# Gate stage of a decoder layer: x turned unrounded, rounded where it leaves PSUM

## The chip, the cores and the metric

The kernel runs on one core of a Trainium2 chip. The metric is the device time of one execution in microseconds (us); lower is better. A core has five engines that run their own instruction queues and meet only at semaphores: TensorE (PE, with its weight loads as PEld), VectorE (DVE), ScalarE (ACT), GpSimd (POOL) and SyncE (SP), which here only issues DMAs. On-chip memory is SBUF; PE writes its results into PSUM, from where ACT and DVE fetch them.

## The reference

One decoder layer over 16 x 512 tokens of width 512: self-attention with a running memory, layer norm, cross-attention, layer norm, a quantised feed-forward block, layer norm. The change lies in the feed-forward block, and in the first two lines of it that count here:

```python
def act_qdq(x):                       # 16-bit rounding, one scale for the whole tensor
    scale = jnp.maximum(jnp.max(jnp.abs(x)) / 32767.0, 1e-12)
    return jnp.clip(jnp.round(x / scale), -32768.0, 32767.0) * scale

x = act_qdq(x)
gate = act_qdq(x @ lpbq_dequant(w_gate).T)     # w_gate: 1536 x 512, 4-bit blocks of 32
...
```

So x needs the maximum over all 8192 x 512 values before it can be rounded, and the matmul needs x turned, with the 512 features on the partitions.

## The kernel before, in words

The kernel is a row of stages, one behind the other: self-attention, cross-attention, gate, up, product maximum, down. A stage is a block in which every engine has its own program, and all engines meet at its end; so a stage that ends earlier moves all the later ones forward.

The change is in `gate_stage`. It works in 16 blocks b of 512 tokens, and in each block over 12 slices j of 128 gate columns. The main work is line 1281: for each slice 4 x 3 matmuls of 128x512 (x and the weights are each split into a high and a low part in a reduced float type, and three of the four products are summed). ACT moves the finished slice from PSUM to SBUF with the scale xs[:, 1:2] (line 1328), and DVE takes two maxima of it (lines 1401 and 1402).

How x gets to the matmul, before the change, for block b:

- SP loads 512 x 512 floats of x into `x_in` (`load_x`, line 1214).
- ACT rounds them into the 16-bit tile `x_int`, multiplying with 1/scale, xs[:, 2:3] (`round_x`, line 1294).
- DVE writes these integers back over `x_in` as floats (`float_x`, line 1345).
- PE turns `x_in` in 16 transposes of 128x128, four for each of the four feature groups k (`transposes`, line 1255), into a PSUM tile `turn` with two halves; the group after next waits until ACT has moved the half.
- ACT moves each group to the 16-bit tile `xt_int` (`move`, line 1300), then makes the high part of all four (`high`, line 1304), and DVE the low part (`low`, line 1349). SP also stores `xt_int` to HBM for the up stage.

In block b the rounding of block b + 1 stands in ACT's program at j = 1, the conversion in DVE's at j = 2, the transposes and moves at j = 4 to 7, the high part at j = 8 and the low part at j = 9. Block 0's x is prepared ahead of the loops.

The weights take a way of their own: DVE quantises a slice of 128 rows w in five operations (`quantise`, lines 1359 to 1371), PE turns it (`turn_w`, line 1263), ACT makes the high part (`high_w`, line 1309) and DVE the low part (`low_w`, line 1376). During block 0 this runs slice by slice ahead of the matmuls; in blocks 1 to 12 one slice for the up stage is done in each block.

The start of the stage is ordered by hand. DVE: the maximum per partition, `quantise(0)`, `quantise(1)`, `low_w(0)`, then the scale xs from the maximum that POOL has spread over the partitions, then `float_x(0)` and `low(0)`. PE: `turn_w(0)`, the four groups of block 0, and then the loop, which waits for `low(0)` before anything else. ACT: `high_w(0)`, the wait for xs, `round_x(0)`, four moves, `high(0)`.

Of the kernel before, what the change touches and what calls it, by code (L numbers as in the profile page):

```python
# [11 lines left out]
I16 = mybir.dt.int16  # L12
# [4 lines left out]
ACT = mybir.ActivationFunctionType  # L17
# [3 lines left out]
P = 128  # L21
D = 512
# [14 lines left out]
def wait(eng, sem, value):  # L37

    if not isinstance(value, int) or value > 0:
        eng.wait_ge(sem, value)  # L40
# [1132 lines left out]
def gate_stage(nc, ident, x_top, x2, gate, xt_kept, w_gate, w_up, wg_hi, wg_lo, wu_hi, wu_lo, xt_hi, xt_lo, xs, gate_top, gate_max, NBLK):  # L1173

    K = D // P
# [3 lines left out]
    with ExitStack() as ctx:  # L1179
        def sb(name, shape, dt=F32):  # L1180
            return ctx.enter_context(nc.sbuf_tensor("ga_" + name, shape, dt))

        def sem(name):
            return nc.alloc_semaphore("ga_" + name)

        x_in = sb("x_in", [P, 4, D])
        x_int = sb("x_int", [P, 4, D], I16)
        xt_int = sb("xt_int", [P, 2, K, TB], I16)
        stage = sb("stage", [P, NG, 4, TB])
        part, total = sb("part", [P, 1]), sb("total", [P, 1])  # L1190
# [3 lines left out]
        turn = ctx.enter_context(nc.psum_tensor("ga_turn", [P, 2, TB], F32))  # L1194
        w_psum = ctx.enter_context(nc.psum_tensor("ga_w_psum", [P, 2, D], F32))
        reduced, everywhere, xs_done = sem("reduced"), sem("everywhere"), sem("xs_done")
        x_loaded, x_rounded, x_ready = sem("x_loaded"), sem("x_rounded"), sem("x_ready")
        turned, moved, hi_done, lo_done = sem("turned"), sem("moved"), sem("hi_done"), sem("lo_done")
        products, evacuated, topped = sem("products"), sem("evacuated"), sem("topped")
        stored = [sem(f"stored{s}") for s in range(NG)]  # L1200
# [6 lines left out]
        def weight(w):  # L1207
            return (w_gate, wg_hi, wg_lo, w) if w < J else (w_up, wu_hi, wu_lo, w - J)
# [37 lines left out]
        @block.tensor  # L1246
        def _(pe):
            def transposes(b, k):
                n = b * K + k
                if k == 0:  # L1250
                    pe.wait_ge(x_ready, b + 1)
                if n >= 2:
                    pe.wait_ge(moved, n - 1)
                for t in range(4):
                    last = nc.tensor.transpose(turn[:, k % 2, t * P:(t + 1) * P], x_in[:, t, k * P:(k + 1) * P], ident[:, :])
                last.then_inc(turned, 1)

            def turn_w(w):
                pe.wait_ge(w_dequant, w + 1)
                if w >= 2:  # L1260
                    pe.wait_ge(w_lo_done, w - 1)
                for k in range(K):
                    last = nc.tensor.transpose(w_psum[:, w % 2, k * P:(k + 1) * P], w_deq[:, w % 2, k * P:(k + 1) * P], ident[:, :])
                last.then_inc(w_turned, 1)

            turn_w(0)
            for k in range(K):
                transposes(0, k)
            for b in range(NBLK):
                pe.wait_ge(lo_done, b + 1)  # L1270
                for j in range(J):
                    n = b * J + j
                    if b == 0 and j + 1 < J:
                        turn_w(j + 1)
                    if b == 0:
                        pe.wait_ge(w_lo_done, j + 1)
                    if n >= 4:
                        pe.wait_ge(evacuated, n - 3)
                    for k in range(K):
                        for m, (w, x) in enumerate(((wg_hi, xt_hi[b % 2]), (wg_hi, xt_lo[b % 2]), (wg_lo, xt_hi[b % 2]))):  # L1280
                            mm = nc.tensor.matmul(acc[:, n % 4, :], w[:, k, j * P:(j + 1) * P], x[:, k, :],  # L1281
                                                  start=(k == 0 and m == 0), stop=(k == K - 1 and m == 2))
                    mm.then_inc(products, 1)
                    if j in (4, 5, 6, 7) and b + 1 < NBLK:
                        transposes(b + 1, j - 4)
                    if j == 8 and 1 <= b <= J:
                        turn_w(J + b - 1)

        @block.scalar
        def _(act):  # L1290
            def round_x(b):
                act.wait_ge(x_loaded, b * 16 + 16)
                wait(act, x_ready, b)
                nc.scalar.activation(x_int[:, :, :], x_in[:, :, :], ACT.Copy, scale=xs[:, 2:3]).then_inc(x_rounded, 1)

            def move(b, k):
                act.wait_ge(turned, b * K + k + 1)
                if b >= 2 and k == 0:
                    act.wait_ge(x_stored[b % 2], b // 2 * 16)
                nc.scalar.activation(xt_int[:, b % 2, k, :], turn[:, k % 2, :], ACT.Copy).then_inc(moved, 1)  # L1300

            def high(b):
                act.wait_ge(moved, b * K + K)
                nc.scalar.activation(xt_hi[b % 2][:, :, :], xt_int[:, b % 2, :, :], ACT.Copy).then_inc(hi_done, 1)

            def high_w(w):
                src, hi, lo, r = weight(w)
                act.wait_ge(w_turned, w + 1)
                nc.scalar.activation(hi[:, :, r * P:(r + 1) * P], w_psum[:, w % 2, :].rearrange("p (k m) -> p k m", k=K), ACT.Copy).then_inc(w_hi_done, 1)

            high_w(0)
            act.wait_ge(xs_done, 3)
            round_x(0)
            for k in range(K):
                move(0, k)
            high(0)
            for b in range(NBLK):
                more = b + 1 < NBLK
                for j in range(J):
                    n = b * J + j  # L1320
                    if b == 0 and j + 1 < J:
                        high_w(j + 1)
                    if j == 1 and more:
                        round_x(b + 1)
                    act.wait_ge(products, n + 1)
                    if b >= 1 and j % 4 == 0:
                        act.wait_ge(stored[j // 4], b * 16)
                    nc.scalar.activation(stage[:, j // 4, j % 4, :], acc[:, n % 4, :], ACT.Copy, scale=xs[:, 1:2]).then_inc(evacuated, 1)  # L1328
                    if j in (4, 5, 6, 7) and more:
                        move(b + 1, j - 4)  # L1330
                    if j == 8 and more:
                        high(b + 1)
                    if j == 9 and 1 <= b <= J:
                        high_w(J + b - 1)
# [5 lines left out]

        @block.vector
        def _(dve):
            def float_x(b):
                dve.wait_ge(x_rounded, b + 1)
                nc.vector.tensor_copy(x_in[:, :, :], x_int[:, :, :]).then_inc(x_ready, 1)

            def low(b):
                dve.wait_ge(hi_done, b + 1)
                nc.vector.tensor_tensor(xt_lo[b % 2][:, :, :], xt_int[:, b % 2, :, :], xt_hi[b % 2][:, :, :], ALU.subtract).then_inc(lo_done, 1)
# [23 lines left out]
            def low_w(w):  # L1373
                src, hi, lo, r = weight(w)
                dve.wait_ge(w_hi_done, w + 1)
                nc.vector.tensor_tensor(lo[:, :, r * P:(r + 1) * P], w_psum[:, w % 2, :].rearrange("p (k m) -> p k m", k=K),  # L1376
                                        hi[:, :, r * P:(r + 1) * P], ALU.subtract).then_inc(w_lo_done, 1)
# [7 lines left out]
            nc.vector.tensor_scalar(xs[:, 1:2], total[:, :], 1.0 / QMAX, 1e-12, ALU.mult, ALU.max).then_inc(xs_done, 1)  # L1385
            dve.wait_ge(xs_done, 2)
            nc.vector.reciprocal(xs[:, 2:3], xs[:, 1:2]).then_inc(xs_done, 1)
            float_x(0)
            low(0)
            for b in range(NBLK):  # L1390
                more = b + 1 < NBLK
                for j in range(J):
                    n = b * J + j
                    if b == 0 and j + 1 < J:
                        low_w(j + 1)
                    if b == 0 and j + 2 < J:
                        quantise(j + 2)
                    if j == 2 and more:
                        float_x(b + 1)
                    dve.wait_ge(evacuated, n + 1)  # L1400
                    nc.vector.tensor_reduce(gate_max[:, n:n + 1], stage[:, j // 4, j % 4, :], AX, ALU.max)  # L1401
                    nc.vector.tensor_reduce(gate_top[:, n:n + 1], stage[:, j // 4, j % 4, :], AX, ALU.max,
                                            apply_absolute_value=True).then_inc(topped, 1)
                    if j == 5 and 1 <= b <= J:
                        quantise(J + b - 1)
                    if j == 9 and more:
                        low(b + 1)
                    if j == 10 and 1 <= b <= J:
                        low_w(J + b - 1)
# [694 lines left out]
```

## Time and profile before

| What | Value |
|---|---|
| Runs (three) | 4042.78, 4045.0, 4047.38 us; median 4045.0 |
| Profiled execution | 4045.03 us, its span 4043.2 us |
| PE busy over the span | 3642.2 us (90%) |
| DVE, ACT, POOL busy | 2678.8, 1637.9 and 759.4 us (66%, 41%, 19%) |
| Line 1281, three groups of 768 matmuls | 308.2, 302.3 and 301.4 us busy |
| Gate stage in the span | about 2150 to 2753 us |

The shares are averages over stages with different limits. PE's busy time counts matmuls that overlap; what a change is worth is read from the stage that it is in, from the waits of the engine that sets the pace there, and from the order of events where that engine stands still.

### The profile page before, as it was taken

What the parts mean: (1) busy time and instruction counts of PE and PEld (TensorE: products, weight loads), DVE (VectorE), ACT (ScalarE), POOL (GpSimd) and SP (SyncE); (2) the same over time, 40 slices, a digit from 0 to 9 for tenths busy, and PEclk for the clock granted to TensorE, in tenths of its full rate; (3) what the DMA queues carried; (4) which work ended last, traced back from release to release, by engine and by line L of the source; (5) the groups of instructions that cost most, each with busy time, mean ns of one, the idle gap of its engine ahead of it and who ended that gap; (6) DMA issues with size and microseconds to landing.
All of it is one profiled execution on the core that took longest, in us unless ns stands there. A gap on an engine that the chain in (4) does not pass through costs nothing. (4 is left out here: it accounts for less than half of the span.)

```text
span 4043.2 us, 88974 instructions
## 1 busy us (share of the span) xinstructions
PE 3642.2 (90%) x37648; PEld 2925.5 (72%) x37648; DVE 2678.8 (66%) x4597; ACT 1637.9 (41%) x1937; POOL 759.4 (19%) x599
## 2 busy tenths in 40 slices
PE   6999999999999599999996999999999950299999
PEld 5777777777777477777774888887888840288887
DVE  3777777777767467666776666655666657666666
ACT  3333333333322233333332344435888865433332
POOL 1333333333323111111110000001211200022222
PEclk9999999999999799999997999999999975699999
DMA  2111111111110222222213333335888879755552
GB/s 79 39 39 50 39 39 39 50 39 39 39 39 29 93 62 73 70 69 74 78 59 107 127 149 148 136 130 224 311 306 308 301 311 417 316 206 215 209 206 76
DMA packets 165176, 539.87 MB, mean 134 GB/s; under 512 B 31328, under 2 KB 31328, under 8 KB 136416
## 3 DMA queue, kind: packets, MB, share of 16 engines
q1 hardware_dynamic: 164832, 534.85, 35.9%
q8 instruction: 268, 4.39, 0.4%
q14 instruction: 76, 0.62, 0.0%
HBM read 325.08 MB, written 209.72 MB: 132 GB/s over the span
## 5 line engine op out<-in xcount | busy, mean ns | idle before, releaser
L1901 PE MATMUL dn_acc<-ffn_wd_hi,dn_o_hi 128*128 128x512 f32 x768 | 299.9, 390 | 53.7 <-DVE dn_o_lo L1930 53.7
L1281 PE MATMUL ga_acc<-ffn_xt_hi,ffn_wg_hi 128*128 128x512 f32 x768 | 308.2, 401 | 0.6 <-DVE ffn_wg_lo L1376 0.6
L1528 PE MATMUL up_acc<-ffn_xt_hi,ffn_wu_hi 128*128 128x512 f32 x768 | 300.1, 391 | 6.8 <-PEq L1179 6.8
L522 POOL TENSOR_SCALAR_AFFINE_SELECT a_p_t<-a_p_t 128x1024 f32<-128x1024 f32 x128 | 198.7, 1574 | 558.1 <-ACT a_p_t L448 558.1
L1281 PE MATMUL ga_acc<-ffn_xt_hi,ffn_wg_lo 128*128 128x512 f32 x768 | 302.3, 394 | 0.0
L1281 PE MATMUL ga_acc<-ffn_xt_lo,ffn_wg_hi 128*128 128x512 f32 x768 | 301.4, 392 | 0.0
L1528 PE MATMUL up_acc<-ffn_xt_lo,ffn_wu_hi 128*128 128x512 f32 x768 | 299.8, 390 | 0.0
L1528 PE MATMUL up_acc<-ffn_xt_hi,ffn_wu_lo 128*128 128x512 f32 x768 | 299.8, 390 | 0.0
L1901 PE MATMUL dn_acc<-ffn_wd_lo,dn_o_hi 128*128 128x512 f32 x768 | 299.5, 390 | 0.0
L1901 PE MATMUL dn_acc<-ffn_wd_hi,dn_o_lo 128*128 128x512 f32 x768 | 299.5, 390 | 0.0
L1401 DVE TENSOR_REDUCE ffn_gate_max<-ga_stage 128x1 f32<-128x512 f32 x192 | 131.4, 685 | 214.9 <-ACT ga_stage L1328 214.9
L1328 ACT ACTIVATE ga_stage<-ga_acc,ffn_xs 128x512 f32<-128x512 f32 x192 | 132.2, 688 | 342.1 <-PE ga_acc L1281 340.0
L1890 ACT ACTIVATE dn_o_hi<-dn_p_int 128x1536 fp32r<-128x1536 int16 x64 | 95.4, 1491 | 340.2 <-PE dn_acc L1901 334.7
L534 POOL TENSOR_TENSOR a_att<-a_att,a_m_out 64x512 f32<-64x512 f32 x128 | 164.5, 1285 | 341.9 <-DVE a_att L641 336.9
L1652 DVE TENSOR_REDUCE ffn_up_top<-up_stage 128x1 f32<-128x512 f32 x192 | 126.0, 680 | 122.1 <-ACT up_stage L1581 122.1
L1901 PEld LDWEIGHTS dn_acc<-ffn_wd_hi,dn_o_hi 128*128 128x128 f32 x768 | 144.7, 188 | 84.1 <-DVE dn_o_lo L1930 54.1
L1913 POOL TENSOR_TENSOR dn_rstd<-dn_var,dn_half 128x1 f32<-128x1 f32 x64 | 124.6, 1947 | 412.6 <-DVE dn_var L1944 412.6
L1086 DVE TENSOR_REDUCE x_top<-x_score 128x4 f32<-128x308 f32 x128 | 55.3, 473 | 188.7 <-PE x_score L899 188.6
L1603 POOL TENSOR_SCALAR up_g_int<-up_g_in,ffn_ms 128x2048 int16<-128x2048 f32 x48 | 104.5, 2177 | 388.1 <-DMA up_g_in<-gate 375.3
L1528 PEld LDWEIGHTS up_acc<-ffn_xt_hi,ffn_wu_hi 128*128 128x128 f32 x768 | 144.8, 189 | 37.3 <-issue 7.2
L448 ACT ACTIVATE a_p_t<-a_score 64x1024 f32<-64x1024 f32 x128 | 130.9, 1023 | 94.1 <-PE a_score L331 92.5
L1281 PEld LDWEIGHTS ga_acc<-ffn_xt_hi,ffn_wg_lo 128*128 128x128 f32 x768 | 145.2, 189 | 31.1
(271 smaller groups left out, 9527.4 us busy)
## 6 DMA issues: line engine op xcount, KB each, us to landing
gate<-ga_stage SPq DMA_DIRECT2D x48, 1024.0 KB, 3.9
up_g_in<-gate SPq DMA_DIRECT2D x48, 1024.0 KB, 8.1
up<-up_stage SPq DMA_DIRECT2D x48, 1024.0 KB, 3.9
ffn_u_in<-up SPq DMA_DIRECT2D x48, 1024.0 KB, 19.5
ffn_u_in<-up SPq DMA_DIRECT2D x14, 3072.0 KB, 10.9
silu<-up_h_int SPq DMA_DIRECT2D x48, 512.0 KB, 4.9
silu_abs<-up_h_abs SPq DMA_DIRECT2D x48, 512.0 KB, 6.2
pt_h_abs<-silu_abs SPq DMA_DIRECT2D x48, 512.0 KB, 19.6
```

Of the source, the lines that this page charges most:

```text
L448: nc.scalar.activation(p_t[rows, g, :, :], score[rows, :, K * S:2 * K * S], ACT.Exp, scale=SCALE).then_inc(s["exped"], 1)
L522: nc.gpsimd.affine_select(out=keys, in_=keys, compare_op=ALU.is_ge, fill=0.0, base=(1 - g) * S, pattern=[[0, HG * K], [1, S]], channel_mul ...
L534: nc.gpsimd.tensor_tensor(att[rows, r, :], att[rows, r, :], m_out[rows, g, :, :].rearrange("p h w -> p (h w)"), ALU.add).then_inc(s["a_add ...
L1281: mm = nc.tensor.matmul(acc[:, n % 4, :], w[:, k, j * P:(j + 1) * P], x[:, k, :], start=(k == 0 and m == 0), stop=(k == K - 1 and m == 2))
L1328: nc.scalar.activation(stage[:, j // 4, j % 4, :], acc[:, n % 4, :], ACT.Copy, scale=xs[:, 1:2]).then_inc(evacuated, 1)
L1401: nc.vector.tensor_reduce(gate_max[:, n:n + 1], stage[:, j // 4, j % 4, :], AX, ALU.max)
L1528: mm = nc.tensor.matmul(acc[:, n % 8, :], w[:, k, j * P:(j + 1) * P], x[:, k, :], start=(k == 0 and m == 0), stop=(k == K - 1 and m == 2))
L1603: nc.gpsimd.tensor_scalar(g_int[:, i % 2, :], g_in[:, i % 2, :], ms[:, 0:1], 1.0, ALU.mult, ALU.mult).then_inc(g_rounded, 1)
L1652: nc.vector.tensor_reduce(up_top[:, n:n + 1], stage[:, i % 4, j, :], AX, ALU.max, apply_absolute_value=True).then_inc(topped, 1)
L1890: nc.scalar.activation(o_hi[:, n % 2, :, :], p_int[:, n % 2, :, :], ACT.Copy).then_inc(s["hi_done"], 1)
L1901: mm = nc.tensor.matmul(acc[:, n % 4, :], o[:, n % 2, j, :], w[:, j, :], start=(j == 0 and m == 0), stop=(j == J - 1 and m == 2))
L1913: nc.gpsimd.tensor_tensor(rstd[:, n % 2, :], var[:, n % 2, :], half[:, :], ALU.pow).then_inc(s["powed"], 1)
```

## The change

ACT's rounding into `x_int` and DVE's conversion back to floats go, with the tile and two semaphores. PE turns the floats of `x_in` as they were loaded, waiting for the load itself, and ACT multiplies with 1/scale and rounds where it moves the turned values out of PSUM. In the start of the stage two of block 0's four groups of transposes now stand ahead of `turn_w(0)` in PE's program, and two behind it.

```diff
-        x_int = sb("x_int", [P, 4, D], I16)
...
             def transposes(b, k):
                 n = b * K + k
                 if k == 0:
-                    pe.wait_ge(x_ready, b + 1)
+                    pe.wait_ge(x_loaded, b * 16 + 16)
...
+            transposes(0, 0)
+            transposes(0, 1)
             turn_w(0)
-            for k in range(K):
-                transposes(0, k)
+            transposes(0, 2)
+            transposes(0, 3)
...
-            def round_x(b):
-                act.wait_ge(x_loaded, b * 16 + 16)
-                wait(act, x_ready, b)
-                nc.scalar.activation(x_int[:, :, :], x_in[:, :, :], ACT.Copy, scale=xs[:, 2:3]).then_inc(x_rounded, 1)
...
-                nc.scalar.activation(xt_int[:, b % 2, k, :], turn[:, k % 2, :], ACT.Copy).then_inc(moved, 1)
+                nc.scalar.activation(xt_int[:, b % 2, k, :], turn[:, k % 2, :], ACT.Copy, scale=xs[:, 2:3]).then_inc(moved, 1)
...
             act.wait_ge(xs_done, 3)
-            round_x(0)
             for k in range(K):
                 move(0, k)
...
-                    if j == 1 and more:
-                        round_x(b + 1)
...
-            def float_x(b):
-                dve.wait_ge(x_rounded, b + 1)
-                nc.vector.tensor_copy(x_in[:, :, :], x_int[:, :, :]).then_inc(x_ready, 1)
...
-            float_x(0)
             low(0)
...
-                    if j == 2 and more:
-                        float_x(b + 1)
```

## Rows read from the trace of the kernel before

**Rows 1.** Busy time by stretch: PE, PEld, DVE, ACT, POOL, then granted clock, DMA share, GB/s.

```profile
2235.00:2269.00 34.00, 34.00 (x161) 28.11 (x160) 20.48 (x32) 13.35 (x20) 0.00 (x0) 1.00 0.36 136
...
2702.00:2736.00 34.00, 34.00 (x157) 28.20 (x156) 17.47 (x25) 11.50 (x16) 0.00 (x0) 1.00 0.27 109
```

**Rows 2.** Waits of PE in the gate stage: total us, times, longest us.

```profile
PE ga_w_psum L1263 <- DVE ga_w_deq L1371: 21.4, 8, 11.8
PE ga_turn L1255 <- DVE ga_x_in L1345: 7.2, 1, 7.2
```

**Rows 3.** Timeline of the stage's start: start us, length us, instruction, idle before and releaser.

```profile
2151.24 0.43 SPq L1214 DMA_DIRECT2D ga_x_in<-x  x1
...
2156.13 1.11 PE L1263 MATMUL ga_w_psum<-ident,ga_w_deq 128*128 128x128 f32 x4 [11.77 <-DVE ga_w_deq L1371]
2157.28 0.60 ACT L1309 ACTIVATE ffn_wg_hi<-ga_w_psum 128x512 fp32r<-128x512 f32 x1 [18.98 <-PE ga_w_psum L1263]
...
2160.04 0.68 DVE L1376 TENSOR_TENSOR ffn_wg_lo<-ga_w_psum,ffn_wg_hi 128x512 fp32r<-128x512 f32 x1
...
2161.08 2.00 ACT L1294 ACTIVATE ga_x_int<-ga_x_in,ffn_xs 128x2048 int16<-128x2048 f32 x1 [3.21 <-DVE ffn_xs L1387]
...
2164.40 3.56 PE L1255 MATMUL ga_turn<-ident,ga_x_in 128*128 128x128 f32 x16 [7.16 <-DVE ga_x_in L1345]
2165.55 0.60 ACT L1300 ACTIVATE ga_xt_int<-ga_turn 128x512 int16<-128x512 f32 x1 [2.47 <-PE ga_turn L1255]
...
2166.40 0.60 ACT L1300 ACTIVATE ga_xt_int<-ga_turn 128x512 int16<-128x512 f32 x1 [0.26 <-PE ga_turn L1255]
...
2168.62 1.91 ACT L1304 ACTIVATE ffn_xt_hi<-ga_xt_int 128x2048 fp32r<-128x2048 int16 x1
```

**Rows 4.** Loads of x_in, issue to landing: block 0 alone, then all 16 blocks.

```profile
DMA to landing us min/median/max: 5.6/5.6/5.6
...
DMA to landing us min/median/max: 5.6/7.3/8.6
```

**Rows 5.** Instructions by line: count, shortest, median, longest in ns, first and last start.

```profile
L1300 ACT ACTIVATE ga_xt_int<-ga_turn x64: 588/588/597, 2165.6 to 2708.9; 128x512 int16<-128x512 f32 x64
...
L1328 ACT ACTIVATE ga_stage<-ga_acc,ffn_xs x192: 687/689/692, 2178.6 to 2752.4; 128x512 f32<-128x512 f32 x192
...
L1255 PE MATMUL ga_turn<-ident,ga_x_in x256: 270/272/476, 2164.4 to 2708.5; 128*128 128x128 f32 x128
...
L835 PE MATMUL x_wide<-ident,x_x_in x256: 272/273/477, 1378.1 to 2068.8; 128*128 128x128 f32 x128
```

**Rows 6.** Timeline within block 0, slices 1 to 4.

```profile
2179.71 2.00 ACT L1294 ACTIVATE ga_x_int<-ga_x_in,ffn_xs 128x2048 int16<-128x2048 f32 x1
...
2181.84 0.69 ACT L1328 ACTIVATE ga_stage<-ga_acc,ffn_xs 128x512 f32<-128x512 f32 x1
...
2183.84 0.65 PE L1263 MATMUL ga_w_psum<-ident,ga_w_deq 128*128 128x128 f32 x4 [2.04 <-DVE ga_w_deq L1371]
...
2185.32 0.63 PE L1281 MATMUL ga_acc<-ffn_xt_hi,ffn_wg_hi 128*128 128x512 f32 x1
...
2185.75 0.63 PE L1281 MATMUL ga_acc<-ffn_xt_lo,ffn_wg_hi 128*128 128x512 f32 x1
...
2188.32 1.22 DVE L1345 CAST ga_x_in<-ga_x_int 128x2048 f32<-128x2048 int16 x1
...
2188.88 0.69 ACT L1328 ACTIVATE ga_stage<-ga_acc,ffn_xs 128x512 f32<-128x512 f32 x1 [3.74 <-PE ga_acc L1281]
...
2189.58 0.40 PE L1281 MATMUL ga_acc<-ffn_xt_hi,ffn_wg_lo 128*128 128x512 f32 x1
...
2189.60 0.69 DVE L1401 TENSOR_REDUCE ffn_gate_max<-ga_stage 128x1 f32<-128x512 f32 x1
...
2189.82 0.39 PE L1281 MATMUL ga_acc<-ffn_xt_hi,ffn_wg_hi 128*128 128x512 f32 x1
...
2199.83 0.69 DVE L1401 TENSOR_REDUCE ffn_gate_max<-ga_stage 128x1 f32<-128x512 f32 x1 [1.20 <-ACT ga_stage L1328]
```

More of the change, by code:

```diff
@@ L1196, in gate_stage @@
         reduced, everywhere, xs_done = sem("reduced"), sem("everywhere"), sem("xs_done")
-        x_loaded, x_rounded, x_ready = sem("x_loaded"), sem("x_rounded"), sem("x_ready")
+        x_loaded = sem("x_loaded")
         turned, moved, hi_done, lo_done = sem("turned"), sem("moved"), sem("hi_done"), sem("lo_done")
```

## The prediction

> **What bounds the kernel now.** I read three views of the gate stage, since all the edits are in it and a microsecond that its end gains is a microsecond for every stage behind it.
>
> First the busy time by stretch, over blocks 1 to 15. The reader is to see that PE is busy for 34.00 of 34.00 us in the first stretch and in the last (the first and last of nine; PE reads 34.00 in each), at a granted clock of 1.00, while DVE is busy for 17 to 20 us and ACT for 12 to 13 us [rows 1]. There PE sets the pace, and ACT and DVE have slack. Second the waits: PE waits in this stage only at the start and in block 0. For block 0's x it waits 7.2 us, and for quantised weights 21.4 us in 8 waits, the longest of them, 11.8 us, ahead of the first slice [rows 2]; so seven waits of 9.6 us in all lie within block 0. Third the timeline of the start and of block 0, to see which event each of these waits hangs on [rows 3, 6].
>
> **The steady blocks: no gain.** In blocks 1 to 15 the change takes a rounding of 2.0 us from ACT and a conversion of 1.2 us from DVE [rows 6], and makes four moves on ACT dearer. All of that lies beside a PE that never waits. What PE itself does stays: 16 transposes for each block, of the same type and size. Their operand now holds unrounded floats; the cross-attention stage turns floats as they were loaded from a tile of the same shape, at a median of 273 ns against 272 ns here [rows 5]. One ns on 256 transposes is 0.3 us, on either side of zero; I take 0. The new wait of the first transpose is for the load instead of the conversion that came after it. Queued behind it on PE are the matmuls of the next slice, but x of block b + 1 is asked for in block b - 1, lands at most 8.6 us later [rows 4], and is turned no earlier than slice 4 of block b, after the end of the stretch that has no PE wait at all: 0, and the same cover holds for SP's queue, whose order is unchanged.
>
> **The start of the stage: step by step.** Before, from the row where ACT begins to round (2161.08) to the row where it begins `high(0)` (2168.62), 7.54 us pass [rows 3]: rounding, conversion, transposes, moves. Now the transposes need only the load.
>
> 1. The load of x is issued at 2151.24 and lands 5.6 us later, at 2156.84 [rows 3, 4].
> 2. From the first transpose to ACT's first move it is 1.15 us (2164.40 to 2165.55), and the next group of four follows 0.85 us later (2166.40). `turn_w(0)`, also four transposes, took 1.15 us to ACT as well (2156.13 to 2157.28) [rows 3]. So the groups k = 0 and 1 occupy PE from 2156.84 to 2158.54, and `turn_w(0)`, which before ran at 2156.13, is now queued behind them: it starts at 2158.54 and reaches ACT at 2159.69.
> 3. `high_w(0)` takes 0.60 us and the next engine starts 0.04 us after it: `low_w(0)` on DVE at 2160.33, against 2160.04 before, where `quantise(1)` still occupied DVE. That is 0.29 us late. Behind `low_w(0)` in DVE's program stands the scale xs, which released ACT 1.04 us after its start (2161.08 less 2160.04): now at 2161.37.
> 4. ACT's moves now read the pointer scale. This form, from PSUM to 16 bits with a scale, is in no row. The same move without a scale takes 588 ns, and the slice moved from PSUM with such a scale into floats takes 689 ns [rows 5]. I take 0.69 us, the nearest row with the scale; the ends are 0.59 and, at twice the difference, 0.79. Back to back I count a start 0.72 us after the last (0.62 before, plus 0.10). The Trainium skill, "ScalarE: Activation LUTs", section "What ACT_TABLE_LOAD costs", says that every per-partition pointer operand of an ACTIVATE adds about 93 ns; the difference of these two rows, 101 ns, bears it out although their output types differ. By it a move would be an estimated 0.68 us, and the saving below would be larger by 0.02 us.
> 5. Moves 0 and 1: 2161.37 to 2162.06, and to 2162.78. Group 2 needs the first half of `turn` free: it starts at 2162.11, and reaches ACT at 2163.26. Group 3 follows at 2162.96 and reaches ACT at 2164.11; its move ends at 2164.80.
> 6. `high(0)` at 2164.83 instead of 2168.62: 3.79 us earlier. With moves of 0.59 us it is 3.99, with 0.79 it is 3.59.
>
> What follows, `high(0)`, `low(0)`, `turn_w(1)` and the matmuls, is the same chain as before, moved forward. Two loads come along: the second block's x is asked for when the fourth group has turned, some 3.8 us earlier, and nothing waits for it before slice 4.
>
> **Block 0.** Here DVE is often the limit, because it quantises a weight slice in every j, so a conversion taken from it could count. It stood between `quantise(4)` and the maxima of slice 2, from 2188.32 to about 2189.54. But the maxima had to wait for ACT's slice in any case, which was moved from 2188.88 to 2189.57; they began at 2189.60 [rows 6]. Without the conversion DVE waits there, as it does for slice 4 (1.20 us idle) [rows 6]: gain 0. The cover is PE's slow stretch: the matmuls of slice 2 start 0.43 us apart (2185.32, 2185.75), against 0.24 us for slice 3 (2189.58, 2189.82), after PE had been idle for 2.04 us [rows 6]; 512 columns in 0.43 us are the 1.2 GHz level of the clock, the other is the 2.4 GHz level. If slice 2 ran at the full clock throughout, the matmuls from 2185.32 to about 2188, seven at 0.43 us, would take 1.3 us less, and the 1.22 us would be saved. ACT's rounding at 2179.71 ended at 2181.71, and the slice behind it was moved from 2181.84 [rows 6], 0.13 us later: hidden by PE's products, gain 0. I take 0 for block 0, between 0 and 1.22 us; the cap on any gain there is the 9.6 us of PE's waits.
>
> **The sum.** 3.79 us at the start, 0 in block 0, 0 after it: 4045.03 less 3.79 is 4041.2 us. The profiled execution is 0.03 us above the median of the three runs, which lie within 2.4 us of it, so no correction. A change of less than 0.2% (8.1 us) can't be told from none in a measurement of this kernel.
>
> **The rivals.**
>
> Full clock in slice 2: if the start, moved by 3.8 us, meets the clock otherwise, the conversion's 1.22 us are saved too (4040.0), and a slow stretch that goes, seven matmuls at 0.19 us more, gives another 1.3 us: 4038.7. For it: the slow stretches come and go with PE's idle time. Against it: the idle of 2.04 us ahead of slice 2 is DVE's quantising, which the change leaves alone.
>
> Late load: `turn_w(0)` now stands behind x, and through `low_w(0)` so does the scale. At the longest landing of the 16 loads, 8.6 us [rows 4], x is there at 2159.84, `turn_w(0)` starts at 2161.54, xs comes at 2164.37 and `high(0)` 3.46 us after that at 2167.83: only 0.79 us are left, 4044.2. For it: 7.3 us is the median landing [rows 4]. Against it: those others share the queue with the gate's stores, block 0's does not.
>
> Slower: block 0 at the half clock. The place is slices 2 to 10, the price is what a slice at the half clock costs above DVE's pitch. A slice there needs 12 x 0.43 plus 0.85 for its weight, 6.0 us. From the maxima of slice 2 (2189.60) to those of slice 4 (2199.83) it is 10.23 us for two slices, one of them slow [rows 6]; so DVE's own pitch lies between 10.23 less 6.0, 4.2 us, and half of 10.23, 5.1. A further slow slice costs 0.9 to 1.8 us, and I take 1.4: three of them eat the gain, and six give 4045.0 - 3.8 + 8.4 = 4049.6. For it: two of the first four slices were slow already. Against it: PE's waits of block 0 sum to 9.6 us in seven, of which the two of 2 us are the ones ahead of slow slices.
>
> The change doesn't deliver: the scale comes so late (POOL's maximum, say) that ACT can't start its moves before today's transposes: 4045. Against it: xs released ACT at 2161.08, when x had landed for 4.2 us.
>
> **How the numbers follow.** Forecast 0.56; full clock in slice 2, 0.2; late load 0.1; half clock in block 0, 0.09; no delivery 0.05. The range reaches from 4038.0 (the rival at 4038.7 with part of the runs' scatter of 2.4 us) to 4045.0 (late load or no gain at the median). Only more than 8.1 us counts as faster or slower: the cases on the fast side end at 6.3 us, so faster gets 0.04 for what no row shows; slower, above 4053.1, needs nine slow slices, 0.03; the same 0.93.
>
> **What would show it.** In the changed trace ACT's rounding and DVE's conversion are gone, the first transposes start about 5.6 us after the load is issued, moves take about 690 ns, and from the issue of the load to the start of `high(0)` it is 13.6 us instead of 17.4. In block 0 DVE idles about 1.2 us ahead of slice 2's maxima. Between blocks 1 and 15 PE is still never idle, and its 12 slices of a block take as long as now. The prediction is wrong if the stage's start is shortened by less than 3 us, if block 0 changes by more than 1.5 us, or if a stage behind the gate stage changes its own length.

## The result and the profile after

The changed kernel takes 4036.6 us (median of 11 runs, 4031.67 to 4039.76) against 4045.0 us (11 runs of the kernel before beside them, 4037.98 to 4053.79): a ratio of 0.9981 with a 95% interval of 0.9972 to 0.9989. The forecast was 4041.2 us with a range of 4038.0 to 4045.0, so the time came out below the range, and about twice the forecast gain. The profiled execution took 4035.37 us, with a span of 4033.7 us.

The start of the gate stage, in the timeline of the changed kernel (start us, length us, instruction, idle before and releaser), answers to [rows 3]:

```profile
2145.02 0.43 SPq L1213 DMA_DIRECT2D ga_x_in<-x  x1
...
2150.58 1.97 PE L1254 MATMUL ga_turn<-ident,ga_x_in 128*128 128x128 f32 x8 [12.44 <-DMA ga_x_in<-x]
...
2152.34 1.06 PE L1262 MATMUL ga_w_psum<-ident,ga_w_deq 128*128 128x128 f32 x4
...
2154.07 0.69 DVE L1365 TENSOR_TENSOR ffn_wg_lo<-ga_w_psum,ffn_wg_hi 128x512 fp32r<-128x512 f32 x1 [0.23 <-ACT ffn_wg_hi L1305]
...
2155.12 1.27 ACT L1296 ACTIVATE ga_xt_int<-ga_turn,ffn_xs 128x512 int16<-128x512 f32 x2 [1.08 <-DVE ffn_xs L1376]
...
2157.86 0.69 ACT L1296 ACTIVATE ga_xt_int<-ga_turn,ffn_xs 128x512 int16<-128x512 f32 x1 [0.17 <-PE ga_turn L1254]
...
2158.58 1.91 ACT L1300 ACTIVATE ffn_xt_hi<-ga_xt_int 128x2048 fp32r<-128x2048 int16 x1
```

Read against the load's issue, not against the span's start: the first transpose comes 5.56 us after it, `high(0)` 13.56 us after it. Before, `high(0)` came 17.38 us after the issue [rows 3]; the prediction's chain gives 13.59. The move with a scale, by instructions of one line (shortest, median, longest in ns), against [rows 5]:

```profile
L1296 ACT ACTIVATE ga_xt_int<-ga_turn,ffn_xs x64: 680/681/687, 2155.1 to 2699.3; 128x512 int16<-128x512 f32 x64
```

PE's waits in the stage (total us, times, longest us) answer to [rows 2], and two stretches of blocks 1 to 15 (busy PE, PEld, DVE, ACT, POOL, then granted clock, DMA share, GB/s) to [rows 1]:

```profile
PE ga_turn L1254 <- DMA ga_x_in<-x: 12.4, 1, 12.4
PE ga_w_psum L1262 <- DVE ga_w_deq L1360: 9.7, 7, 2.0
PE ga_w_psum L1262 <- DVE ffn_xt_lo L1338: 5.0, 1, 5.0
PE ga_turn L1254 <- ACT ga_xt_int L1296: 2.5, 1, 2.5
```

```profile
2225.00:2259.00 34.00, 34.00 (x161) 28.16 (x160) 19.48 (x30) 12.78 (x18) 0.00 (x0) 1.00 0.37 135
2692.00:2726.00 34.00, 34.00 (x157) 28.14 (x156) 17.46 (x25) 11.81 (x16) 0.00 (x0) 1.00 0.26 105
```

The 7.2 us wait for the conversion is gone. The wait for the load is 12.4 us long only because it counts from the last stage's matmuls: it took the place of the 11.8 us for the first weights. The 9.7 us for weights in block 0 is what it was, and so is the 5.0 us for `low(0)`. The 2.5 us is new: the third group of block 0 waits there for ACT's first move, and so for the scale. PE is still never idle after block 0.

So the start of the gate stage did what was forecast, and the total did not. The table cuts every profile of this study into stages (us). The attention stages and the gate stage begin with their first load of x, the up and down stages with their first matmul, and the product maximum with its first load of weights. The granted clock is that of the cross-attention stage:

| Profile | Self-att. | Cross-att. | Clock there | Gate | Up | Maximum | Down |
|---|---|---|---|---|---|---|---|
| before | 1352.2 | 795.1 | 0.96 | 607.9 | 538.3 | 214.0 | 531.8 |
| c1, before | 1347.9 | 815.8 | 0.94 | 607.7 | 538.3 | 213.8 | 531.9 |
| e3, before | 1349.0 | 788.9 | 0.97 | 608.9 | 537.5 | 214.3 | 531.2 |
| after | 1347.4 | 793.6 | 0.97 | 604.5 | 538.4 | 213.6 | 532.0 |
| c2, after | 1350.3 | 809.0 | 0.95 | 604.2 | 538.3 | 213.6 | 532.0 |
| e1, after | 1350.9 | 793.8 | 0.96 | 604.5 | 538.4 | 213.6 | 532.0 |
| e2, after | 1354.7 | 797.3 | 0.96 | 604.3 | 538.4 | 213.6 | 532.0 |
| c3 | 1348.0 | 800.4 | 0.96 | 604.4 | 536.9 | 213.4 | 531.3 |
| c4 | 1345.4 | 799.2 | 0.96 | 607.7 | 538.1 | 213.4 | 532.0 |
| d1 | 1346.6 | 790.2 | 0.97 | 605.2 | 537.0 | 214.3 | 532.5 |
| d2 | 1350.5 | 793.4 | 0.96 | 600.5 | 537.3 | 213.6 | 531.4 |
| e4 (as d2) | 1350.2 | 791.2 | 0.96 | 600.5 | 537.2 | 214.0 | 531.2 |
| d3 | 1352.8 | 803.8 | 0.95 | 599.9 | 537.5 | 213.8 | 531.4 |

Of the 9.5 us between the first two spans, 3.35 us are the gate stage's and 6.2 us were there before it began, in stages that the change does not touch.

### The profile page after: what moved, and what is told of

Its sections match the earlier page's. It is cut to its first block and busy times, and to the rows that moved or that the text cites. A ratio compares the mean times of both kernels' runs of the same rounds, so it can differ in the third digit from the quotient of the medians.

```text
span 4033.7 us, 88927 instructions
## 1 busy us (share of the span) xinstructions
PE 3637.3 (90%) x37648; PEld 2923.1 (72%) x37648; DVE 2655.4 (66%) x4581; ACT 1614.0 (40%) x1921; POOL 761.0 (19%) x599
```

## The experiments

Two theories: A, the change is worth the gate stage's start and the rest of the difference is scatter of the attention stages; B, blocks 1 to 15 gain as well.

**c1, the kernel before, unchanged.**

> The kernel before, unchanged, timed against itself: how far two medians of one program lie apart. Theory A (the change is worth its start alone, 3.4 to 3.8 us; the rest of the 8.4 us between the medians lies in stages that it does not touch): ratio within 0.9990 to 1.0010, and the time from the first load of self-attention to the first load of the gate stage again differs from 2151.2 us by some us in this one profile, while the gate stage (its first load of x to the first matmul of the up stage) is 607.9 us within 1 us. Theory B (blocks 1 to 15 gain too, by the load taken from ACT and DVE): the same ratio, but the first 2151 us repeat within 1 us.

Ratio 0.9995 (0.9978 to 1.0012): medians 4045.82 us (12 runs) and 4047.55 us (35 runs, from 4032.04 to 4065.35). The gate stage took 607.7 us, the stages ahead of it 16.3 us more than in the first profile. Cross-attention of this profile in one stretch, and then of the first profile of the changed kernel (columns as above):

```profile
1351.80:2167.60 815.80, 739.95 (x4928) 579.77 (x4928) 532.66 (x1094) 264.49 (x484) 118.32 (x130) 0.94 0.23 72
```

```profile
1351.40:2145.00 793.60, 721.56 (x4928) 565.50 (x4928) 529.27 (x1094) 264.10 (x484) 118.85 (x130) 0.97 0.24 74
```

The same 4928 matmuls keep PE busy for 18.4 us more, while ACT and POOL are busy for the same time: the granted clock is 0.94 against 0.97. Theory A's reading holds: one program, and 16.3 us of difference ahead of the gate stage.

**c2, the changed kernel again.**

> The changed kernel, unchanged, timed again. Theory A: ratio 0.9991 (3.6 us less) within 0.0008, gate stage 604.5 us within 1 us. Theory B: ratio 0.9981 again (7.7 us less).

Ratio 0.9989 (0.9971 to 1.0007), gate stage 604.2 us: as A says, though the interval reaches to B's value.

**c3, the start alone.** Blocks 1 to 15 keep the rounding and the conversion:

```diff
                 if k == 0:
-                    pe.wait_ge(x_ready, b + 1)
+                    if b == 0:
+                        pe.wait_ge(x_loaded, 16)
+                    else:
+                        pe.wait_ge(x_ready, b)
...
-                nc.scalar.activation(xt_int[:, b % 2, k, :], turn[:, k % 2, :], ACT.Copy).then_inc(moved, 1)
+                nc.scalar.activation(xt_int[:, b % 2, k, :], turn[:, k % 2, :], ACT.Copy, **({"scale": xs[:, 2:3]} if b == 0 else {})).then_inc(moved, 1)
...
+            transposes(0, 0)
+            transposes(0, 1)
             turn_w(0)
...
-            round_x(0)
...
-            float_x(0)
```

> Only block 0's x is turned unrounded, with the order of PE's start as in the change; blocks 1 to 15 are rounded and converted as before. Theory A: as the changed kernel, gate stage 604.5 us within 1 us, ratio 0.9991. Theory B: the gate stage stays some 4 us longer than the changed one's time would need, ratio 0.9991 where the changed kernel shows 0.998.

Gate stage 604.4 us: the whole of the gain, though blocks 1 to 15 keep their roundings and conversions. The ratio, 0.9982 (0.9969 to 0.9996), lies as far down as the changed kernel's first one, and the stage's length doesn't account for that either.

**c4, blocks 1 to 15 alone.** Block 0's x goes the old way:

```diff
-                    pe.wait_ge(x_ready, b + 1)
+                    if b == 0:
+                        pe.wait_ge(x_ready, 1)
+                    else:
+                        pe.wait_ge(x_loaded, b * 16 + 16)
...
-                nc.scalar.activation(xt_int[:, b % 2, k, :], turn[:, k % 2, :], ACT.Copy).then_inc(moved, 1)
+                nc.scalar.activation(xt_int[:, b % 2, k, :], turn[:, k % 2, :], ACT.Copy, **({"scale": xs[:, 2:3]} if b > 0 else {})).then_inc(moved, 1)
...
-                    if j == 1 and more:
-                        round_x(b + 1)
...
-                    if j == 2 and more:
-                        float_x(b + 1)
```

> Block 0's x goes the old way, with rounding, conversion and PE's old order; blocks 1 to 15 are turned unrounded and rounded where they leave PSUM. Theory A: no gain, gate stage 607.9 us within 1.3 us (the conversion in slice 2 of block 0 is hidden behind the wait for the slice), ratio within 0.9992 to 1.0008. Theory B: about 4 us less, ratio 0.9990.

Gate stage 607.7 us, ratio 0.9995 (0.9980 to 1.0010): theory B falls. The traces show it directly too: from ACT's move of block 0's last slice to that of block 15's it is 522.0 to 522.1 us in all thirteen profiles of the table, with or without the change. In block 0 the timeline shows what stands where the conversion stood, ahead of slice 2's maxima:

```profile
2185.88 0.69 ACT L1329 ACTIVATE ga_stage<-ga_acc,ffn_xs 128x512 f32<-128x512 f32 x1 [3.67 <-PE ga_acc L1284]
...
2186.61 0.69 DVE L1400 TENSOR_REDUCE ffn_gate_max<-ga_stage 128x1 f32<-128x512 f32 x1 [1.13 <-ACT ga_stage L1329]
```

DVE idles for 1.13 us in place of 1.22 us of conversion: work taken from ahead of a wait becomes wait.

**d1, the order of PE's start undone.**

```diff
-            transposes(0, 0)
-            transposes(0, 1)
             turn_w(0)
-            transposes(0, 2)
-            transposes(0, 3)
+            for k in range(K):
+                transposes(0, k)
```

> The changed kernel with `turn_w(0)` ahead of all four groups of transposes again. Theory A (by the prediction's steps): the two early groups delay `low_w(0)` and with it the scale by 0.29 us, and are done before the scale in either order; so the start of `high(0)` comes 13.27 us after the load's issue instead of 13.56. Rival: the order is needed, because the transposes behind `turn_w(0)` come too late for the scale: then more than 13.6 us.

`high(0)` came 14.19 us after the issue, so neither 13.27 nor, by its own reason, the rival. The timeline shows why:

```profile
2147.79 0.69 DVE L1346 TENSOR_REDUCE ga_w_top<-ga_w_in 128x16 f32<-128x512 f32 x1 [2.22 <-DMA ga_w_in<-in_w_gate]
...
2151.38 1.27 ACT L1294 ACTIVATE ga_xt_int<-ga_turn,ffn_xs 128x512 int16<-128x512 f32 x2 [4.00 <-DVE ffn_xs L1374]
...
2154.84 1.91 ACT L1298 ACTIVATE ffn_xt_hi<-ga_xt_int 128x2048 fp32r<-128x2048 int16 x1
```

DVE began `quantise(1)` 7.14 us after the issue of x, having waited 2.22 us for the load of slice 1's weights; in the changed kernel it began after 6.18 us. From there to `high(0)` it is 7.05 us here and 7.38 us there (2151.20 to 2158.58). So the old order is 0.33 us shorter in this pair, near the 0.29 worked out, and a load of weights that landed 1 us later outweighed it. The first two groups of transposes were done some 2 us before the scale. This kernel was timed once (4031.37 us), so only its timeline is used.

**d2 and e4, the scale ahead of `low_w(0)`**, on top of d1:

```diff
             quantise(1)
-            low_w(0)
             dve.wait_ge(everywhere, 1)
...
+            low_w(0)
             low(0)
```

> On top of that, DVE works out the scale ahead of `low_w(0)` instead of behind it. Theory A: the scale is released 9.2 us after the load's issue instead of 10.1, `high(0)` starts at 12.65 us, and the gate stage takes 603.4 us. Rival (POOL's maximum, hidden behind `low_w(0)` so far, becomes the wait): `high(0)` stays at 13.2 us. The whole time shows either poorly: two medians of one program have lain 1.7 us apart.

`high(0)` came 12.56 us after the issue, with the moves released 9.10 us after it (12.65 and 9.2 expected). But the gate stage took 600.5 us, 2.9 us less than forecast: from `high(0)` on it is 587.9 us, against 591.0 us in the changed kernel. The timeline of slices 1 and 2:

```profile
2174.92 0.66 PE L1262 MATMUL ga_w_psum<-ident,ga_w_deq 128*128 128x128 f32 x4 [1.78 <-DVE ga_w_deq L1358]
...
2175.65 0.39 PE L1280 MATMUL ga_acc<-ffn_xt_lo,ffn_wg_hi 128*128 128x512 f32 x1
2175.88 0.40 PE L1280 MATMUL ga_acc<-ffn_xt_hi,ffn_wg_lo 128*128 128x512 f32 x1
```

Slice 2 runs with 0.23 us between matmuls, the 2.4 GHz level, though PE was idle for 1.78 us ahead of it; in the changed kernel, after 2.04 us, it falls to the 1.2 GHz level (0.42 us between matmuls) with its fourth matmul:

```profile
2174.16 0.66 PE L1262 MATMUL ga_w_psum<-ident,ga_w_deq 128*128 128x128 f32 x4 [2.04 <-DVE ga_w_deq L1360]
...
2175.72 0.63 PE L1282 MATMUL ga_acc<-ffn_xt_lo,ffn_wg_hi 128*128 128x512 f32 x1
2176.14 0.63 PE L1282 MATMUL ga_acc<-ffn_xt_hi,ffn_wg_lo 128*128 128x512 f32 x1
...
2179.20 0.69 ACT L1321 ACTIVATE ga_stage<-ga_acc,ffn_xs 128x512 f32<-128x512 f32 x1 [3.75 <-PE ga_acc L1282]
...
2179.92 0.69 DVE L1387 TENSOR_REDUCE ffn_gate_max<-ga_stage 128x1 f32<-128x512 f32 x1 [1.20 <-ACT ga_stage L1321]
```

Whether that was luck, e4 asked with the same kernel:

> The kernel with the old order on PE and the scale ahead of `low_w(0)`, again. Its slices 1 and 2 followed each other at 5.2 and 4.6 us in one profile, where six profiles of the others showed 7.0 and 3.2: PE's slow stretches in slices 2 and 4 were absent. Theory A (that pattern belongs to where its slice 0 starts): the same again, gate stage 600.5 us within 0.6. Rival (it is chance from execution to execution): 7.0 and 3.2 as in the others, gate stage 603.4 us.

The same pattern again (slices 1 to 2 and 2 to 3 5.1 and 4.6 us apart), and 600.5 us. In both, slice 0 itself was shorter: 4.30 and 4.19 us from its first matmul to ACT's move, against 4.66 to 5.51 us in the ten profiles with slow slices. Why was not tested. Both timings give a ratio of 0.998 (0.9968 to 0.9992, and 0.9967 to 0.9992). By its gate stage this version is shorter than both kernels; against the changed kernel, these 4 us can't be told from the scatter of the totals.

**d3, PE kept busy ahead of slice 0**, on top of d2:

```diff
+            for _ in range(20):
+                nc.tensor.transpose(acc[:, 3, 0:P], ident[:, :], ident[:, :])
             for b in range(NBLK):
                 pe.wait_ge(lo_done, b + 1)
```

> On top of that, PE runs 20 transposes of the identity, whose results nothing reads, between the fourth group of x and the wait for `low(0)`, so that the matmuls of slice 0 don't follow idle time. Theory A (the rest of the stage, from `high(0)` to the up stage, took 590.5 us before and 591.0 after since slice 0 ran at 1.2 GHz for longer): slice 0's matmuls start 0.24 us apart instead of 0.43, and the rest of the stage takes 588.6 to 589.5 us. Rival: transposes don't bring the clock up: 590.5 us as before.

From the timeline:

```profile
2172.48 3.01 PE L1269 MATMUL ga_acc<-ident 128*128 128x128 f32 x20
...
2178.70 0.40 PE L1282 MATMUL ga_acc<-ffn_xt_hi,ffn_wg_lo 128*128 128x512 f32 x1
...
2178.93 0.40 PE L1282 MATMUL ga_acc<-ffn_xt_hi,ffn_wg_hi 128*128 128x512 f32 x1
```

Slice 0 starts at the 2.4 GHz level, and the rest of the stage takes 586.9 us, 3.6 less than in the kernel before instead of the 1 to 1.9 expected, because slices 2 and 4 were not slow either. But they were not slow in d2 already, so the added transposes account only for the 1.0 us against d2; as `high(0)` came 0.4 us later here, the stage is 0.6 us shorter. Ratio 0.9973 (0.9963 to 0.9982).

**e1, e2 and e3, more runs of both kernels.** Open was whether the attention stages themselves are shorter with the change.

> The changed kernel again. Open is whether the difference of 8.4 us between the first two medians is the gate stage's 3.3 to 3.8 us and scatter of the stages ahead of it, or whether those stages are shorter by some 4 us with the change. Theory A (scatter): over this and the next run together the mean lies 2 to 5 us below the mean of the kernel before, and the gate stage takes 604.3 us within 0.6 us. Rival: 7 us or more below it.

> As the run ahead of it: the changed kernel, to be taken together with it.

> The kernel before again, as a control. Theory A: ratio within 0.9990 to 1.0010, gate stage 607.8 us within 0.6 us, self-attention and cross-attention together anywhere from 2137 to 2165 us. Rival: together never below 2147 us, the lowest of the two profiles of it so far.

The 24 runs of e1 and e2 have a mean of 4038.5 us, against 4043.1 us for the 35 of the kernel before beside them: 4.6 us less, where A said 2 to 5 and the rival 7 or more (ratios 0.9991 and 0.9985; the control e3 1.0003, 0.9993 to 1.0013). In e3 the two attention stages of the kernel before took 2137.9 us together, below every profile of the changed kernel (the four of it lie between 2141.1 and 2159.4): the rival falls there too. One number of mine missed: e3's gate stage took 608.9 us, not 607.8 within 0.6, since `high(0)` came 18.9 us after the issue. The load of x landed late there too (6.88 us), but ACT did not wait for it:

```profile
2149.41 0.69 DVE L1359 TENSOR_REDUCE ga_w_top<-ga_w_in 128x16 f32<-128x512 f32 x1 [2.74 <-DMA ga_w_in<-in_w_gate]
...
2153.00 2.00 ACT L1294 ACTIVATE ga_x_int<-ga_x_in,ffn_xs 128x2048 int16<-128x2048 f32 x1 [4.53 <-DVE ffn_xs L1387]
```

ACT's rounding waited for the scale, and began 11.15 us after the issue of x (9.84 us in the first profile). The scale stands behind `quantise(1)` in DVE's program, which began after 7.56 us instead of 6.25: as in d1, it was the load of slice 1's weights that came late.

All runs together, 47 of the changed kernel and 105 of the one before with its controls (without the 19 beside d2 and d3, where the changed kernel was not timed), have means of 4038.8 and 4044.4 us: 5.6 us, and from their standard deviations of 6.4 and 6.1 us this is uncertain by about 2.2 us. The stage's 3.8 us (608.2 less 604.4, the means of three and four profiles) lies within that.

## Why the prediction was right and wrong

**The start: right, to 0.03 us in this profile.** 13.56 us from issue to `high(0)` against 13.59. The load landed as counted, `turn_w(0)` came behind the two groups, `low_w(0)` and the scale behind it, and the move took 681 ns where 0.69 us was taken. The sentence drawn from the Trainium skill, "ScalarE: Activation LUTs", section "What ACT_TABLE_LOAD costs", agrees: about 93 ns for a pointer operand, and 681 less 588 [rows 5] is 93. The other three profiles of the changed kernel show 13.56, 13.80 and 13.52 us.

**The rest of the stage: 0 forecast, 0.5 us lost here.** From `high(0)` to the up stage it was 590.5 us and is 591.0. Slice 0 was slower in this pair: from its first matmul to ACT's move it took 4.98 us before,

```profile
2173.67 0.77 PE L1281 MATMUL ga_acc<-ffn_xt_hi,ffn_wg_hi 128*128 128x512 f32 x1
...
2178.65 0.69 ACT L1328 ACTIVATE ga_stage<-ga_acc,ffn_xs 128x512 f32<-128x512 f32 x1 [3.99 <-PE ga_acc L1281]
```

and 5.33 us in the changed kernel, where the clock came up only with its last matmul:

```profile
2163.64 0.77 PE L1282 MATMUL ga_acc<-ffn_xt_hi,ffn_wg_hi 128*128 128x512 f32 x1
...
2168.97 0.69 ACT L1321 ACTIVATE ga_stage<-ga_acc,ffn_xs 128x512 f32<-128x512 f32 x1 [4.35 <-PE ga_acc L1282]
```

"The same chain as before, moved forward" overlooked that a chain of matmuls after idle time does not keep its length from one execution to the next: slice 0 took 4.98, 4.98 and 5.51 us in the three profiles of the kernel before, and 5.33, 5.04, 5.13 and 5.21 us in the four of the changed one. That the change itself makes it longer is not shown. The rest of the stage was 590.0 to 590.5 us before and is 590.6 to 591.0.

The gain in the stage is so 3.35 us in the first pair and 3.8 us as a mean. That this mean meets the forecast of 3.79 us is partly luck: it leans on e3's late load of weights. Without e3 it is 3.4 us.

**Block 0 and the steady blocks: right.** c4 shows both at once: 607.7 us. The conversion's cover, slice 2 at the slow clock, held in all profiles of the changed kernel (1.20 us of DVE idle in the first), so the rival "full clock in slice 2" did not come about with this change. It did with d2, where the rest of the stage is 3.1 us shorter than in the changed kernel; 1.0 us of that is slice 0 itself (5.33 less 4.30), so about 2 us stand against the 2.5 us that the rival was given. Half clock in block 0 did not come about, nor did the late load in the first profile; landing times scatter by 1 to 1.5 us in either kernel. The late load's path shows in e1, a changed kernel: x landed 0.96 us later than in the first profile, and ACT's first move came 0.96 us later. Slice 1's weights were late by as much, but DVE's `low_w(0)` had to wait 0.24 us for `high_w(0)`, which stands behind x. `high(0)` came only 0.24 us later, as the second pair of groups was turned in 1.23 us there instead of 1.97.

**The step that failed: the scatter.** None of the three signs of being wrong that the text names came about: the start is 3.82 us shorter, block 0 behind it 0.4 us longer, and the stages behind it changed by 0.4 us at most. What missed is the sum's "the three runs lie within 2.4 us of it, so no correction", and a range whose lower end takes part of those 2.4 us. All that lies ahead of the gate stage went into the sum as fixed, and in the first pair it was 6.2 us shorter. The term was mis-sized: 105 runs of the kernel before lie between 4031.69 and 4065.35 us, with a standard deviation of 6.1 us. The three shown happened to lie close together. By an estimate from these 6.1 us, a median of 11 such runs is uncertain by about 2 us (one standard error) and the difference of two by about 3, so a true 3.8 us can show as 8.4. The range should have reached below 4036 for that alone. That the first eleven runs lay so low was chance as far as the runs show: the mean of all 47 of the changed kernel, 4038.8 us, lies within the forecast's range. "A change of less than 0.2% can't be told from none" was in the text and was not carried into the range.

**What stays open.** Why the granted clock of the cross-attention stage differs from one execution to the next (0.94 to 0.97, by and large the lower the longer that stage takes in the table) was not tested. That the attention stages gain 1 or 2 us with the change is not excluded by the totals; no profile shows it.

## What to carry to other kernels

Compare stages, not totals: the gate stage repeats within 0.4 us over four profiles of the changed kernel and within 1.2 us over three of the kernel before. So its gain shows in one profile of each kernel (3.2 to 4.8 us, whichever pair is taken), where over forty runs hardly settle it. Before giving a range, ask how far single runs of the same program lie apart; three that agree say little. And freeing an engine ahead of a wait gives only a longer wait: here 15 roundings and 15 conversions were worth nothing, and the one pair ahead of the first matmul everything.

## What the runs showed of the hardware

The slow stretches of block 0 come back from execution to execution. Slice 2 fell to the 1.2 GHz level in all ten profiles in which slice 0 took 4.66 us or longer, and slice 4 in nine of them; neither was slow in the three in which slice 0 reached the full clock sooner (d2, e4, d3). The length of PE's idle time alone does not decide it: ahead of the slow slices it was 2.02 to 2.05 us, but slice 4 of e3 ran at the 2.4 GHz level throughout after 2.05 us, and slice 0 of d3 after 2.25 us. In d2, e4 and d3 the idle time ahead of slice 2 was shorter too (1.78, 1.67 and 1.19 us), so what decides stays open. From `high(0)` on, d2 is 3.1 us shorter than the changed kernel (591.0 less 587.9), nearly as much as the change itself gains; 1.0 us of it is slice 0, and the rest the slow slices.

Transposes bring the clock up. In d3 the first seven of the twenty start 0.21 us apart and the last thirteen 0.11 us apart, and slice 0 then ran at the 2.4 GHz level after 2.25 us of idle time. The kernel before shows it too, in its start, where PE did nothing but transposes after 7.16 us of idle time (columns as in [rows 1]):

```profile
2164.40:2166.00 1.60, 1.60 (x8) 1.56 (x8) 0.00 (x0) 0.45 (x1) 0.00 (x0) 0.50 0.05 10
...
2168.00:2170.00 2.00, 0.00 (x0) 0.00 (x0) 0.00 (x0) 1.97 (x2) 0.00 (x0) 1.00 0.16 37
```

The granted clock is 0.50 during the first of the sixteen transposes and 1.00 behind them. The Trainium skill, "TensorE: Matmul & The Clock Gate", section "Part 4: PE-mode transpose", says that the full clock doesn't engage for transposes; these two profiles differ from it, and the measurement decides here.
